# Cross attention: the scores of four heads in one matmul, with q as the weights and masked copies of k moving

**Profiler page.** One profiled execution on the slowest core, in us unless ns is written; L12 is line 12 of the kernel. 1 busy time (PEld: TensorE's weight loads), 2 busy tenths in 40 slices (PEclk: granted clock), 3 DMA queues, 4 the chain that ended last, 5 costly groups with the idle time before them and its releaser, 6 DMA issues. The chain is left out here.

```text
span 2202.4 us, 34290 instructions
## 1 busy us (share of the span) xinstructions
PE 1681.4 (76%) x12397; PEld 1499.1 (68%) x12397; DVE 1565.6 (71%) x2410; ACT 1269.2 (58%) x2420; POOL 807.0 (37%) x427
## 2 busy tenths in 40 slices
PE   5465757655669996999999987996888835999980
PEld 2355545554568775989999976885777725999970
DVE  3998989989957775347767565664877764677656
ACT  4576766855636664447878633332555515888860
POOL 2988887798710000240000153443333343000005
PEclk8776878777789998999999998998999967999995
DMA  5001100000010002035666329001000016666623
GB/s 180 29 30 36 33 29 29 30 29 29 19 39 11 10 6 85 24 104 197 218 223 214 113 89 315 0 0 38 13 11 10 1 58 240 222 211 208 224 90 107
DMA packets 91810, 195.70 MB, mean 89 GB/s; under 512 B 16848, under 2 KB 66640, under 8 KB 80016
## 3 DMA queue, kind: packets, MB, share of 16 engines
q1 hardware_dynamic: 73952, 165.86, 22.6%
q0 software_dynamic: 6144, 16.79, 2.4%
q10 hardware_dynamic: 11568, 11.14, 1.5%
HBM read 150.37 MB, written 43.38 MB: 88 GB/s over the span
## 5 line engine op out<-in xcount | busy, mean ns | idle before, releaser
L87 PE MATMUL e_u<-e_xnt_lo,e_w_hi 128*128 128x256 f32 (+1 forms) x800 | 255.5, 319 | 32.8 <-DVE e_w_lo L2209 14.6
L384 PE MATMUL m_ps_t<-ident,m_h 128*128 128x128 f32 x512 | 102.2, 365 | 219.2 <-DVE m_h L686 189.1
L87 PE MATMUL e_a<-e_w_lo,e_hid_hi 128*128 128x256 f32 x928 | 262.6, 283 | 0.0
L88 PE MATMUL e_a<-e_w_hi,e_hid_lo 128*128 128x256 f32 x928 | 262.5, 283 | 0.0
L89 PE MATMUL e_a<-e_w_hi,e_hid_hi 128*128 128x256 f32 x928 | 262.4, 283 | 0.0
L88 PE MATMUL e_u<-e_xnt_hi,e_w_lo 128*128 128x256 f32 (+1 forms) x800 | 242.9, 304 | 0.0
L89 PE MATMUL e_u<-e_xnt_hi,e_w_hi 128*128 128x256 f32 (+1 forms) x800 | 242.1, 303 | 0.0
L384 PEld LDWEIGHTS m_ps_t<-ident,m_h 128*128 128x128 f32 x512 | 81.0, 188 | 232.7 <-DVE m_h L686 201.4
L671 DVE RECIPROCAL m_quot<-m_quot 128x512 f32<-128x512 f32 x64 | 212.8, 3331 | 27.6 <-POOL m_quot L266 27.3
L1759 DVE TENSOR_TENSOR e_hid_lo<-e_hid,e_hid_hi 128x256 fp32r<-128x256 f32 (+1 forms) x216 | 108.6, 503 | 173.1 <-ACT e_hid_hi L1575 170.9
L1568 ACT ACTIVATE e_hid<-e_u,e_b 128x256 f32<-128x256 f32 (+1 forms) x216 | 115.9, 536 | 138.8 <-PE e_u L89 136.6
(11 more groups left out here) (391 smaller groups left out, 4760.0 us busy)
## 6 DMA issues: line engine op xcount, KB each, us to landing
e_raw<-in_e_W SPq DMA_DIRECT2D x90, 1024.0 KB, 4.8
m_b_all<-m_rows SPq DMA_DIRECT2D x32, 512.0 KB, 3.7
regions<-zeros SPq DMA_DIRECT2D x1, 16384.0 KB, 53.5
sorted_out<-e_block_out ACTq DMA_DIRECT2D x42, 256.0 KB, 2.2
e_block_in<-regions SPq DMA_DIRECT2D x23, 256.0 KB, 3.2
e_b<-in_e_b SPq DMA_DIRECT2D x45, 128.0 KB, 5.0
sorted_in<-zeros SPq DMA_DIRECT2D x1, 4864.0 KB, 18.2
e_block_in<-sorted_in SPq DMA_DIRECT2D x19, 256.0 KB, 5.3
```

Source lines behind the costliest of these rows:

```text
L87: nc.tensor.matmul(out, lh, rl, start=first, stop=False, skip_group_check=skip)
L88: nc.tensor.matmul(out, ll, rh, start=False, stop=False, skip_group_check=skip)
L384: last = nc.tensor.transpose(ps_t[:, b // 2, left:left + P], h[:, at, k, c, b * P:(b + 1) * P], ident[:])
```

**Starting point.**

| what | us |
|---|---|
| median of 3 runs | 2202.63 |
| profiled execution | 2204.21, span 2202.4 |
| TensorE busy in the span | 1681.4 (76%) |
| VectorE, ScalarE, GpSimd busy | 1565.6, 1269.2, 807.0 |
| first cross attention, 660 to 840 us: TensorE / VectorE / ScalarE / GpSimd busy | 164.97 / 130.28 / 116.31 / 7.61 |
| second cross attention, 1570 to 1730 us: the same | 139.90 / 125.68 / 89.82 / 58.94 |
| granted TensorE clock in these two stretches | 1.00 / 0.98 |

**Reference program.**

```python
x = x + _L0_xattn_ref(_layernorm(x), ctx_1024, ctx_1024, ...)
...
x = x + _L1_xattn_ref(_layernorm(x), ctx_1024, ctx_1024, mask_SxS2_fk0, mask_BxS2_bf0, ...)

def _L1_xattn_ref(Q_input, K_input, V_input, causal_mask, padding_mask, ...):
    B, S, E, H = (2, 512, 256, 16)
    D = E // H                                   # 16 features a head
    Q, K, V = (proj(a, W, b) for ...)            # a @ W.T + b, split in 16 heads
    scores = jnp.einsum('bhqd,bhkd->bhqk', Q, K) * scale
    scores = jnp.where(padding_mask[:, None, None, :], NEG, scores)
    scores = scores + causal_mask
    attn = jax.nn.softmax(scores, axis=-1)
    ctx = jnp.einsum('bhqk,bhkd->bhqd', attn, V)
    return ctx.transpose(0, 2, 1, 3).reshape(b, -1, E) @ W_o.T + b_o
```

**Modification.** q of 64 partitions (four heads) becomes the weights of one matmul a slot, straight from its projection, without copies. k is kept in four copies side by side, each with the rows of every fourth head alone, scaled by 1/4 (the score's scale) in the constant `side`; the 512 columns that move through are these four copies. ScalarE makes two copies and VectorE two, in one slot per unit, where eight were made in two slots. A slot's heads are now four neighbours. ScalarE copies the turned probabilities ahead of the heads, and everything from the heads' copy to the update of x lies one slot earlier (GATHER 6 to ADD 12).

```diff
-    TURN, USE, GATHER, BACK, SCALE, HEADS_TURN, PROJECT, ADD = 2, 3, 7, 8, 9, 10, 11, 13
+    TURN, USE, GATHER, BACK, SCALE, HEADS_TURN, PROJECT, ADD = 2, 3, 6, 7, 8, 9, 10, 12
...
         b_v, b_o = sb("b_v", [P, DM]), sb("b_o", [P, DM])
-        side = sb("side", [P, SIDES])
-        b_scaled = sb("b_scaled", [P, KT])
+        side = sb("side", [P, 4])
...
         cnt = (sb("cnt_hi", [P, KT, UT], F32R), sb("cnt_lo", [P, KT, UT], F32R))
-        q_all = sb("q_all", [P, KT, UT])
-
-        q = [[sb(f"q{i}_{h}", [P, KT, UT]) for h in range(SIDES)] for i in range(2)]
-        k_t = [sb(f"k{i}", [P, KT, UT]) for i in range(2)]
+        q = [sb(f"q{i}", [P, KT, UT]) for i in range(2)]
+        k_all = sb("k_all", [P, KT, UT])
+
+        k_t = [sb(f"k{i}", [P, KT * UB, 4, SEQ]) for i in range(2)]
         v = sb("v", [P, 2, UB, HEADS, VW])
...
-                        pe.wait_ge(s["q_scaled"], t)
+                        pe.wait_ge(s["q_taken"], t)
...
 
-                        r, cols = c % ROWS, slice(c // ROWS % UB * SEQ, (c // ROWS % UB + 1) * SEQ)
-                        i = c // US % 2
+                        r, b = c % ROWS, c // ROWS % UB
+                        i, m, half = c // US % 2, r // 2, slice(r % 2 * (P // 2), (r % 2 + 1) * (P // 2))
                         pe.wait_ge(taken, n + 1)
                         if c % US == 0:
-                            pe.wait_ge(s["k_taken"], t + 1)
-                        if c % US < ROWS:
-                            pe.wait_ge(s["q_even"], ROWS * t + r + 1)
-                            pe.wait_ge(s["q_odd"], ROWS * t + r + 1)
-                        for m in range(KT):
-                            for o in range(2):
-                                j = 2 * m + o
-                                last = nc.tensor.matmul(ps_s[c % 2][:, j * SEQ:(j + 1) * SEQ],
-                                                        q[i][2 * r + o][:, m, cols], k_t[i][:, m, cols],
-                                                        start=True, stop=True)
-                        last.then_inc(s["scores_ready"], 1)
+                            pe.wait_ge(s["q_taken"], t + 1)
+                            pe.wait_ge(s["k_even"], 2 * t + 2)
+                            pe.wait_ge(s["k_odd"], 2 * t + 2)
+                        nc.tensor.matmul(ps_s[c % 2][:], q[i][half, m, b * SEQ:(b + 1) * SEQ],
+                                         k_t[i][half, m * UB + b, :, :].rearrange("p s t -> p (s t)"),
+                                         start=True, stop=True).then_inc(s["scores_ready"], 1)
...
-                            head = SIDES * (j // 2) + 2 * r + j % 2
+                            head = ROWS * r + j
...
-                def take(t, i):
-                    if not masked:
-                        ac.wait_ge(s["k_ready"], t + 1)
-                        for m in range(KT):
-                            last = nc.scalar.activation(k_t[i][:, m, :], ps_f[0][:, m * UT:(m + 1) * UT], ACT.Identity,
-                                                        bias=b_k[:, m:m + 1])
-                        last.then_inc(s["k_taken"], 1)
+                def keys(t, first=False):
+                    ac.wait_ge(s["k_ready"], t + 1)
+                    if not first:
+                        ac.wait_ge(s["k_odd"], 2 * t)
+                    for m in range(KT):
+                        last = nc.scalar.activation(k_all[:, m, :], ps_f[0][:, m * UT:(m + 1) * UT], ACT.Identity,
+                                                    bias=b_k[:, m:m + 1])
+                    last.then_inc(s["k_taken"], 1)
+
+                def keys_even(t, i):
+                    ac.wait_ge(s["k_taken"], t + 1)
+                    for h in (0, 2):
+                        nc.scalar.activation(k_t[i][:, :, h, :], k_all[:].rearrange("p k (b t) -> p (k b) t", t=SEQ),
+                                             ACT.Copy, scale=side[:, h:h + 1]).then_inc(s["k_even"], 1)
+
+                def take_q(t, i):
                     ac.wait_ge(s["q_ready"], t + 1)
                     for m in range(KT):
-                        last = nc.scalar.activation(q_all[:, m, :], ps_f[1][:, m * UT:(m + 1) * UT], ACT.Identity,
-                                                    bias=b_scaled[:, m:m + 1], scale=HD ** -0.5)
-                    last.then_inc(s["q_scaled"], 1)
-
-                def even_heads(t, i, pairs):
-                    ac.wait_ge(s["q_scaled"], t + 1)
-                    for r in pairs:
-                        nc.scalar.activation(q[i][2 * r][:], q_all[:], ACT.Copy,
-                                             scale=side[:, 2 * r:2 * r + 1]).then_inc(s["q_even"], 1)
+                        last = nc.scalar.activation(q[i][:, m, :], ps_f[1][:, m * UT:(m + 1) * UT], ACT.Identity,
+                                                    bias=b_q[:, m:m + 1])
+                    last.then_inc(s["q_taken"], 1)
 
                 def front(t):
                     turned_high(t)
-                    take(t, 0)
-                    even_heads(t, 0, range(ROWS))
+                    if not masked:
+                        keys(t, True)
+                    take_q(t, 0)
+                    keys_even(t, 0)
 
                 def step(k, c):
+                    n, _, _, there = at(k, c, TURN)
...
+                    if there:
+
+                        ac.wait_ge(s["probs_turned"], ROWS + n + 1)
+                        ac.wait_ge(s["heads_ready"], n + 1)
+                        nc.scalar.activation(probs_t[:, c % 2, :], ps_t[:],
+                                             ACT.Copy).then_inc(s["probs_copied"], 1)
                     if ends(c, GATHER):
                         b = at(k, c, GATHER)[2]
                         ac.wait_ge(s["heads_ready"], 2 + ROWS * b + ROWS)
                         ac.wait_ge(s["heads_back"], b + 1)
                         nc.scalar.activation(heads_t[:].rearrange("p r t -> p (r t)"), ps_o[:],
                                              ACT.Copy).then_inc(s["heads_copied"], 1)
-                    n, _, _, there = at(k, c, TURN)
-                    if there:
-
-                        ac.wait_ge(s["probs_turned"], ROWS + n + 1)
-                        ac.wait_ge(s["heads_ready"], n + 1)
-                        nc.scalar.activation(probs_t[:, c % 2, :], ps_t[:],
-                                             ACT.Copy).then_inc(s["probs_copied"], 1)
                     n, t, _, there = at(k, c, 0)
                     if there:
                         ac.wait_ge(s["shift_ready"], 2 + n + 1)
...
                     if ahead(c, 5):
-                        take(t + 1, (c // US + 1) % 2)
-                    for half in range(2):
-                        if ahead(c, 6 + half):
-                            even_heads(t + 1, (c // US + 1) % 2, (2 * half, 2 * half + 1))
+                        if not masked:
+                            keys(t + 1)
+                        take_q(t + 1, (c // US + 1) % 2)
+                    if ahead(c, 6):
+                        keys_even(t + 1, (c // US + 1) % 2)
 
                 run(ac, front, step)
...
-                def take_k(t, i):
+                def take_k(t, first=False):
                     dve.wait_ge(s["k_ready"], t + 1)
+                    if not first:
+                        dve.wait_ge(s["k_even"], 2 * t)
                     kept = keep[:, bass.ds(t * UB, UB), :].rearrange("p b t -> p (b t)")
                     for m in range(KT):
-                        last = nc.vector.scalar_tensor_tensor(out=k_t[i][:, m, :], in0=ps_f[0][:, m * UT:(m + 1) * UT],
+                        last = nc.vector.scalar_tensor_tensor(out=k_all[:, m, :], in0=ps_f[0][:, m * UT:(m + 1) * UT],
                                                               scalar=b_k[:, m:m + 1], in1=kept, op0=ALU.add,
                                                               op1=ALU.mult)
                     last.then_inc(s["k_taken"], 1)
 
-                def odd_heads(t, i, pairs):
-                    dve.wait_ge(s["q_scaled"], t + 1)
-                    for r in pairs:
-                        nc.vector.tensor_scalar(q[i][2 * r + 1][:], q_all[:], side[:, 2 * r + 1:2 * r + 2], None,
-                                                ALU.mult).then_inc(s["q_odd"], 1)
+                def keys_odd(t, i):
+                    dve.wait_ge(s["k_taken"], t + 1)
+                    for h in (1, 3):
+                        nc.vector.tensor_scalar(k_t[i][:, :, h, :], k_all[:].rearrange("p k (b t) -> p (k b) t", t=SEQ),
+                                                side[:, h:h + 1], None, ALU.mult).then_inc(s["k_odd"], 1)
...
                         dve.wait_ge(s["mask_ready"], 2)
-                        take_k(t, 0)
-                    odd_heads(t, 0, range(ROWS))
+                        take_k(t, True)
+                    keys_odd(t, 0)
                     dve.wait_ge(s["ones_set"], 1)
                     take_v(t, 0)
 
...
```

(26 more changed lines are left out.)

**After the run.** The edit cost 0.89% of the run time.

The changed kernel takes 2222.15 us (median of 4 runs, 2219.61 to 2228.49) beside 2203.09 us for the kernel before; the ratio is 1.0089, with a 95% interval of 1.0071 to 1.0107. The prediction was 2189 us, faster. The profiled execution has a span of 2217.8 us against 2202.4.

A forecast was written before the change was run, and what follows sets the result against it. TensorE was taken to set the pace in both cross attentions. Scores 4, copies 1, masked-stage schedule 10, ends and fronts 1, minus 2 for the update of x, made 14 us less: 2189 us, between 2176 and 2198.

The forecast's parts named there:

- The price of the score matmul: Both cross attentions: two passes of 512 columns replace eight of 128, 0.03 us less a slot, 4 us over 128 slots.
- The first stage gains nothing from the schedule: First cross attention: TensorE's wait for the heads' copy turns into one for the mixed heads' low part; nothing won.
- The masked stage gains 10 us: Masked cross attention: VectorE's low part comes at about 3.0 us, TensorE's wait falls from 1.7 to 1.1 us, 0.6 x 16.
- halving the copies: Half of the masked copies go, with work of ScalarE and VectorE, neither setting the pace: 1 us won.
- The feared loss: VectorE delays the first stage's low part, 0.93 x 16 = 15 us, masked stage gains nothing: 2214 us; slower 0.06 in all.
- the fronts, the ends and the update of x: Fewer slots at each end and front win 1 us; x's update ahead of the context's low part costs some 2 us.

**Why the prediction was wrong.**

The main cause of the slower kernel is the 64-row tile of the score matmul. With 128 rows instead of 64, and nothing else altered, the changed kernel takes 2193.47 us and not 2222.15: 28.7 us. (With 128 rows it leaves out the separation of the two halves, so that each score is a sum of two heads' scores.) With 64 rows alone, the kernel before goes from 2203.96 to 2244.12 us, and to 2238.6 us in the executions whose clock was nearly as before.

**The price of the score matmul is the step that failed.** The prediction took two passes of 512 columns at 0.45 us each from another stage of the kernel, where they run with 128 rows among matmuls of 128 rows, and so 0.9 us a slot instead of 0.97; it counted 0.03 us of that, 4 us won in all. The two figures differ by 0.07, and it gave no reason for counting less, but for 128 rows 0.03 is what the traces show: from the start of the scores to the transposes behind them it is 693.56 - 692.70 = 0.86 us, before the change 695.42 - 694.53 = 0.89, and 0.03 x 128 = 4 us. But the change took 64 rows, and all that stands around the score matmul has 128. In the traces the weights are then not loaded while the work ahead still runs, and the next work's weights not while the scores run: 0.34 us more for a slot that begins behind 128-row work, 0.15 us for one that begins behind the products with v. Of a unit's eight slots six are of the first kind and two of the second, so 16 units lose 16 x (6 x 0.34 + 2 x 0.15) = 37 us. Of this 6 us are hidden, because TensorE then waits less for the mixed heads' low part (28.5 us with 64 rows, 34.2 with 128). That leaves 31 us; the two kernels lie 28.7 us apart, so in place of 4 us won this term is some 25 us lost. The sum of 31 us leaves out the clock: 10.2 us of the changed kernel's two stages ran at 1.2 GHz, with 128 rows none, which can add up to 5 us. So it is 2 to 7 us too high, and what was saved elsewhere was not followed up.

The Trainium skill, page "TensorEngine Tiling (Array Packing)", section Key Properties, states that changing the tiling mode drains TensorE. The traces agree: 0.34 us a slot for a change from 128 rows to 64 and back. The prediction did not weigh it. The profile of the kernel before has the sign too. The heads' transposes, 128 by 128, come behind the products with v, which use tiles of 32 columns, and the weight loads stand idle ahead of them for 3.0 / 16 = 0.19 us a batch tile, put down to issue (first stage, weight loads):

```profile
L1008 PEld LDWEIGHTS x_h<-ident,x_heads_t 128*128 128x128 f32 x64 | 6.7, 140 | 3.0 <-issue 3.0
```

**The first stage gains nothing from the schedule: right.** One wait was to turn into the other. In the first stage TensorE waited 9.2 us for the mixed heads' low part and 7.7 for the heads' copy, and with the change at 128 rows 16.1 us for the low part alone; the stage lasts 187.1 and 186.5 us.

**The masked stage gains 10 us: the forecast wait came, but the gain is not shown to be the schedule's.** With the heads copied one slot earlier, TensorE was to wait no longer 1.7 us a tile for that copy but 1.1 us for the mixed heads' low part. At 128 rows that wait is there (18.1 / 16 us), and the stage goes from 202.7 to 192.8 us between its first and last scores. Yet up to 5 of these 9.9 us are clock, as 10.2 us of this stage ran at 1.2 GHz in the kernel before and none with 128 rows, and 2 us are the cheaper scores (0.03 x 64). That the size fits is in part luck. The schedule alone, without the new copies, won nothing (2202.3 us): TensorE then waited 8.5 us for ScalarE's copy of the turned probabilities instead, which came behind the second pair of q copies. With the new copies, one pair a unit, and 128 rows that wait is 0.6 us. So halving the copies, priced at 1 us because neither engine set the pace by its load, is probably what lets the schedule pay; no run halved them by themselves. The engine that is not the bottleneck still decided when a bank came free.

**The feared loss did not come.** The strongest way to a slower kernel was said to be VectorE, bringing the first stage's low part later by 0.93 us a tile. The waits show none of it: in that stage TensorE waited 14.0 us for the low part in the changed kernel, and before 16.9 us for it and the heads' copy together. With 128 rows the kernel is faster than before. The few us for the fronts, the ends and the update of x were not separated.

**What to carry to other kernels.**

Here a matmul of half the rows was no cheaper by itself, and in a stream of full-height matmuls it was dearer: price the change of tile shape on both sides of it, here some 0.3 us, and look in the profile for weight loads that start only with their own matmul. If only some partitions count, zeros in the others keep the tile shape at the same pass time, as in the kernel before. The new layout would need more masked copies for that, and its time with them was not measured. And when a schedule is moved, ask of every copy on the helping engines which bank it holds up, as their share of busy time does not tell.

**What the runs showed of the hardware.**

- Two passes of 512 columns in fp32 show as 1.02 us with 128 rows whose weights are loaded ahead, and as 1.12 us with 64 rows, where they are not (with 128 rows 1.13 us behind the products with v, where they are not either). Half the rows saved nothing.
- Eight short matmuls in 64 rows behind one another do not stop between themselves: their weight loads take 0.96 us for eight against 0.97 with 128 rows. Going to 64 rows cost 34.7 us with eight such matmul records a slot, at nearly the old clock, and 28.7 us with two: the price is paid where the shape changes, not per matmul.
- In both kernels with 64-row score matmuls the clock fell to 1.2 GHz for 6.8 us soon after the first stage began (from 649.6 and 650.1 us; in the changed kernel TensorE had been busy for 4.2 of the 6.6 us before); in the three with 128 rows it did not. In the one with eight such matmuls a slot the granted clock of the masked stage was 0.89, where the other kernels had 0.97 to 1.00. Why is open.
